# Second expert biases added behind a row's tiles, activation functions and polynomials over other steps, another order of up, down and turns

## What was changed

The second biases (b2, weighted by the shares) of rows 0 to 3 are no longer added by GpSimd in steps 61 to 64 but behind the loop, each after both tiles of its row; those of rows 4 to 6 too come after their tiles, and row 7's comes before its tiles, in the order 0, 1, 2, 3, 7, 4, 5, 6. They read one table of all three b2 rows, loaded after the scores of the last item. The output store of a row waits for its second bias. The up weights of some chunks are split a step earlier or later, and tiles 0 to 5 go up one step earlier (60 to 65). `apply(0)` to `apply(5)`, all in step 64 before, are two each in steps 63, 64 and 65 (the last two between the two evacuations of step 65). The polynomials of rows 4 and 5 are spread by thirds over steps 64 to 66 and the head of the tail; `turn(0)` and `turn(1)` move into step 66. Scratch for the late polynomials moves, and the tail's order changes on ScalarE, VectorE and TensorE.

```diff
@@ -113,11 +113,11 @@
...
         (at(-4), "Q", b, 2), (at(-3), "Q", b, 3)] + [
-        (-1 if early else s - 1 + r, "O", a, r) for r in range(REP)] + [
-        (s + 3 + r, "O", b, r) for r in range(REP)]
-
-
-UP_STEPS = ((53, 54, 55, 55), (56, 57, 58, 59), (52, 54, 59, 60))
+        (-1 if early else s - 1 + r - (u == 7 and r > 1), "O", a, r) for r in range(REP)] + [
+        (s + 3 + r + (u == 7 and r == 0), "O", b, r) for r in range(REP)]
+
+
+UP_STEPS = ((52, 53, 54, 55), (57, 58, 58, 59), (52, 54, 59, 59))
 DOWN_STEPS = {0: (63, 63, 64, 64), 2: (64, 64, 65, 65), 1: (LAST, LAST, LAST, LAST)}
@@ -148,9 +148,12 @@
...
+B2_ROWS = (0, 1, 2, 3, 7, 4, 5, 6)
+
+
 TILES = TOP * B
-UPS_AT = {61 + u: (u,) for u in range(6)}
+UPS_AT = {60 + u: (u,) for u in range(6)}
 SLOTS = 4
@@ -261,9 +264,8 @@
...
         spare = sb("spare", KT * B * P, at=at_hT + 4 * KT * B * P)
-        b2_sum = [spare[:, NE * B * P + HB * P:(NE + 1) * B * P], sb("b2_sum", C, at=at_QT)[:]]
+        b2_sum = sb("b2_sum", C, at=at_QT)
         spare_v = spare[:].rearrange("p (k b t) -> p k b t", k=KT, b=B)
-        late_prep = [sb(f"late_prep_{i}", C, at=at_KT + 4 * i * C) for i in range(2)]
         late_h2 = [sb(f"late_h2_{i}", C, at=at_pT + 4 * i * C) for i in range(2)]
@@ -428,12 +430,12 @@
...
                 return square[:].rearrange("p (k t) -> p k t", k=KT)
-            return (late_prep if r % 2 == 0 else probs)[0][:].rearrange("p (k t) -> p k t", k=KT)
+            return probs[0][:].rearrange("p (k t) -> p k t", k=KT) if r % 2 else spare_v[:, :, 7]
...
                 return even[:].rearrange("p (k t) -> p k t", k=KT)
-            return (late_prep if r % 2 == 0 else probs)[1][:].rearrange("p (k t) -> p k t", k=KT)
+            return probs[1][:].rearrange("p (k t) -> p k t", k=KT) if r % 2 else spare_v[:, :, 6]
@@ -504,17 +506,15 @@
...
                 load(i)
-            sp.wait_ge(s_piece, len(PIECES))
-            for e in range(NE):
-                sp.dma_start(spare_v[:, e, HB:], b2[e].rearrange("(b t) -> b t", t=P).partition_broadcast(P)).then_inc(s_b2_first, 16)
             for i in range(UPS_READY, APART):
...
                 sp.dma_start(raw_cols(i), source(*CHUNKS[i][1:])).then_inc(s_apart[i - APART], 16)
-            sp.wait_ge(s_poly, B - 1)
+            sp.wait_ge(s_S, ITEMS)
             sp.dma_start(b2_bc[:], b2.rearrange("e c -> (e c)").partition_broadcast(P)).then_inc(s_b2, 16)
             for r in range(B):
+                sp.wait_ge(s_b2_sum, B2_ROWS.index(r) + 1)
                 sp.wait_ge(s_moe, TOP * (r + 1))
@@ -606,7 +606,7 @@
...
                 if r == HB:
-                    act.wait_ge(s_S, ITEMS)
+                    act.wait_ge(s_piece, len(PIECES))
                 if r == HB + 1:
@@ -630,6 +630,8 @@
...
                     act.wait_ge(s_h2T, r - HB + 1)
+                if r == HB:
+                    act.wait_ge(s_applied, 2 * 6)
                 from_ = bank(NUMBER["H", r, 0] % RING if r < HB else H_BANKS[r % 2])
@@ -678,6 +680,9 @@
...
                     act.copy(by_head(oT_hi[:]), by_half(bank(PV_BANK))).then_inc(s_oT_hi, 1)
+                if n == 65:
+                    apply(4)
+                    apply(5)
                 if live(n - 2):
@@ -721,10 +726,13 @@
...
                     route_exp(0)
+                if n == 63:
+                    apply(0)
+                    apply(1)
                 if n == 64:
                     terms(4)
-                    for i in range(0, 6):
-                        apply(i)
+                    apply(2)
+                    apply(3)
                 if n == 65:
@@ -733,25 +741,27 @@
...
                         apply(i)
+            a_hi(0)
+            a_hi(1)
             for i in range(APART, len(CHUNKS)):
                 split_hi(i)
+            h2T_evacuate(4)
             terms(7)
-            a_hi(0)
-            a_hi(1)
-            h2T_evacuate(4)
             h2T_evacuate(5)
-            h2T_evacuate(6)
+            a_hi(2)
             for i in range(12, 16):
                 apply(i)
-            a_hi(2)
+            a_hi(3)
+            h2T_evacuate(6)
             apply(16)
             apply(17)
-            a_hi(3)
+            a_hi(4)
             h2T_evacuate(7)
-            a_hi(4)
-            for i in range(18, 24):
+            apply(18)
+            apply(19)
+            a_hi(5)
+            for i in range(20, 24):
                 apply(i)
-            a_hi(5)
             a_hi(6)
@@ -881,8 +891,6 @@
...
                 dve.wait_ge(s_h2_hi, r + 1)
-                if r == HB:
-                    dve.wait_ge(s_b2_sum, HB)
                 from_ = bank(NUMBER["H", r, 0] % RING if r < HB else H_BANKS[r % 2])
@@ -984,7 +992,10 @@
...
                 dve.wait_ge(s_down, u + 1)
-                dve.wait_ge(s_b2_sum, r + 1)
+                if u % (TOP * HB) == 0:
+                    dve.wait_ge(s_share, u // (TOP * HB) + 1)
+                if r == B - 1:
+                    dve.wait_ge(s_b2_sum, B2_ROWS.index(r) + 1)
                 if u > 0:
@@ -1005,6 +1016,8 @@
...
                                       ALU.subtract).then_inc(s_oT_lo, 1)
+                if n == 65:
+                    poly_third(4, 1)
                 if live(n - 2):
@@ -1056,10 +1069,10 @@
...
                     route_experts(0)
+                if live(n):
+                    invert(n)
                 if n == LOGIT_STEP + 3:
                     route_shares(0)
-                if live(n):
-                    invert(n)
                 for r in turned_in(n):
@@ -1068,40 +1081,44 @@
...
                     add_b1(u)
-                if n in (65, 66):
-                    for i in range(3):
-                        poly_third(n - 61, i)
+                if n == 64:
+                    poly_third(4, 0)
+                if n == 65:
+                    poly_third(4, 2)
+                if n == 66:
+                    poly_third(5, 0)
+                    poly_third(5, 1)
             add_item(63)
+            poly_third(5, 2)
+            a_lo(0)
+            a_lo(1)
             poly_third(6, 0)
-            add_b1(5)
+            h2T_evacuate(4)
             poly_third(6, 1)
...
             poly_third(6, 2)
-            a_lo(0)
-            a_lo(1)
-            h2T_evacuate(4)
-            add_b1(7)
             h2T_evacuate(5)
             poly_third(7, 0)
+            a_lo(2)
             poly_third(7, 1)
+            add_b1(7)
+            add_expert(0)
             h2T_evacuate(6)
-            add_expert(0)
-            a_lo(2)
             poly_third(7, 2)
+            a_lo(3)
             add_expert(1)
-            a_lo(3)
+            a_lo(4)
+            add_expert(2)
             h2T_evacuate(7)
-            add_expert(2)
-            a_lo(4)
+            a_lo(5)
+            add_expert(3)
             gate_evacuate(1)
-            add_expert(3)
-            a_lo(5)
+            a_lo(6)
             route_logits(1)
...
             add_expert(4)
-            a_lo(6)
+            a_lo(7)
             add_expert(5)
-            a_lo(7)
             route_shares(1)
@@ -1192,25 +1209,22 @@
...
             def add_b2(r):
-                half = r // HB
-                if r == 0:
-                    pool.wait_ge(s_b2_first, 16 * NE)
-                    pool.wait_ge(s_poly, HB)
-                if r == HB:
+                done = B2_ROWS.index(r)
+                if done == 0:
                     pool.wait_ge(s_b2, 16)
-                    pool.wait_ge(s_poly, B)
-                pool.wait_ge(s_share, half + 1)
+                pool.wait_ge(s_share, r // HB + 1)
+                pool.wait_ge(s_poly, B) if r == B - 1 else pool.wait_ge(s_moe, TOP * (r + 1))
                 row = acc[:, r * C:(r + 1) * C]
...
                     e = load_chosen(pool, u)
-                    b2_row = b2_bc[:, bass.ds(e * C, C)] if half else spare[:, bass.ds(e * (B * P) + HB * P, C)]
-                    link(pool.tensor_tensor(b2_sum[half], b2_row, shares[:, u:u + 1].to_broadcast([P, C]), ALU.mult))
-                    ins = pool.tensor_tensor(row, row, b2_sum[half], ALU.add)
+                    link(pool.tensor_tensor(b2_sum[:], b2_bc[:, bass.ds(e * C, C)], shares[:, u:u + 1].to_broadcast([P, C]),
+                                            ALU.mult))
+                    ins = pool.tensor_tensor(row, row, b2_sum[:], ALU.add)
                     if u % TOP == 0:
...
                         ins.then_inc(s_b2_sum, 1)
-                        pool.wait_ge(s_b2_sum, r + 1)
+                        pool.wait_ge(s_b2_sum, done + 1)
@@ -1234,11 +1248,9 @@
...
                     add_bo((2, 3, 6, 7).index(n))
-                if 61 <= n < 61 + HB:
-                    add_b2(n - 61)
             for i in range(APART, len(CHUNKS)):
                 split_lo(i)
-            for r in range(HB, B):
+            for r in B2_ROWS:
                 add_b2(r)
@@ -1514,28 +1526,29 @@
...
                     values(n - 2)
+                if n == 66:
```

(18 more changed lines are left out.)

## The computation

```python
x = x + attn(cond(x, itok, W, b, lora_As, lora_Bs), Wq, Wk, Wv, Wo, bo)
x = x + ffn(poly(x, coeffs), gate_w, gate_b, w1, b1, w2, b2)

cond(x):  x @ W.T + b + 2 * (x @ A[itok]) @ B[itok]          # rank 16, one adapter per batch row
attn(x):  32 query heads of 128, 8 key/value groups, rope, causal softmax, @ Wo + bo
poly(x):  c0 + c1 x + ... + c7 x^7                           # elementwise
ffn(h):
  ratio = mean|h[text]| / (mean|h[vision]| + 1e-8)           # per batch row
  scores = softmax(concat[h, ratio] @ gate_w + gate_b)       # 3 experts, per token
  top_val, top_idx = top_k(scores, 2); top_val /= sum
  act = [tanh, exact gelu, silu]
  for i in 0, 1:
    e = top_idx[batch row, token 0, i]                       # one expert pair per batch row
    out += top_val[..., i] * (act[e](h @ w1[e] + b1[e]) @ w2[e] + b2[e])
```

## The kernel as it stood

| what | before |
|---|---|
| median of 3 runs (lowest to highest) | 743.76 us (743.15 to 745.18) |
| the profiled execution's own time, its span | 743.39 us, 741.4 us |
| TensorE matmul busy | 712.9 us, 96% of the span |
| TensorE weight load busy | 600.8 us, 81% |
| VectorE busy | 418.9 us, 57% |
| ScalarE busy | 456.0 us, 62% |
| GpSimd busy | 513.0 us, 69% |
| chain that ended last | TensorE 86%, VectorE 5%, issue 2%, SyncE queue 2%, ScalarE 2% |

### One profiled run, no edit

One profiled execution on the slowest core, in us unless ns is written; L12 is line 12 of the kernel. 1 busy time (PEld: TensorE's weight loads), 2 busy tenths in 40 slices (PEclk: granted clock), 3 DMA queues, 4 the chain that ended last, 5 costly groups with the idle time before them and its releaser, 6 DMA issues.

```text
span 741.4 us, 12203 instructions
## 1 busy us (share of the span) xinstructions
PE 712.9 (96%) x3669; PEld 600.8 (81%) x3669; DVE 418.9 (57%) x969; ACT 456.0 (62%) x1244; POOL 513.0 (69%) x489
## 2 busy tenths in 40 slices
PE   5999999999999999999999999999999898879998
PEld 4788888888888888888888888888878776657886
DVE  2643555555555555465555567677467654986333
ACT  4445665656766775666566767777576557546453
POOL 4568789768777987785469648876997778920630
PEclk9999999999999999999999999999999999789999
DMA  7624012102221322221001101121342331210001
GB/s 205 189 70 170 10 29 58 58 15 57 72 73 47 94 73 80 64 75 40 30 28 57 44 29 58 43 71 58 100 108 93 97 93 46 79 43 30 30 15 42
DMA packets 52944, 49.59 MB, mean 67 GB/s; under 512 B 4418, under 2 KB 39122, under 8 KB 52882
## 3 DMA queue, kind: packets, MB, share of 16 engines
q1 hardware_dynamic: 52162, 47.97, 22.0%
q10 hardware_dynamic: 432, 0.59, 0.3%
q0 software_dynamic: 288, 0.27, 0.1%
HBM read 46.72 MB, written 2.10 MB: 66 GB/s over the span
## 4 chain that ended last, share of the span: by engine, by line
PE 86%; DVE 5%; issue 2%; SPq 2%; ACT 2%; POOL 1%; DMA 1%; DVEq 0%; ACTq 0%
PE psum L1249 21%; PE psum L1250 21%; PE psum L1251 21%; PE psum L1375 7%; PE psum L1444 3%; PE psum L1445 3%; PE psum L1446 3%; PE psum L1361 2%; PE psum L1358 1%; PE psum L1472 1%; DMA angles<-c_sin 1%; POOL W_lo L1142 0%; SPq L472 0%; DVE late_prep L875 0%; DMA raw<-in_L_ffn_w 0%
## 5 line engine op out<-in xcount | busy, mean ns | idle before, releaser
L1142 POOL TENSOR_TENSOR W_lo<-raw,W_hi 128x512 fp32r<-128x512 f32 x132 | 171.8, 1323 | 15.0 <-ACT W_hi L570 15.0
L709 ACT ACTIVATE probs<-probs,neg_max 128x64 f32<-128x64 f32 (+1 forms) x256 | 93.0, 364 | 135.9 <-DVE neg_max L1032 135.9
L1223 POOL TENSOR_TENSOR probs<-probs,row_inv 128x128 f32<-128x128 f32 (+1 forms) x128 | 62.1, 506 | 122.7 <-DVE row_inv L861 122.5
L1249 PE MATMUL psum<-hT_hi,W_hi 128*128 128x512 f32 x320 | 129.9, 406 | 0.0
L1251 PE MATMUL psum<-hT_hi,W_lo 128*128 128x512 f32 x320 | 125.3, 392 | 0.0
L1250 PE MATMUL psum<-hT_lo,W_hi 128*128 128x512 f32 x320 | 125.2, 391 | 0.0
L1249 PE MATMUL psum<-W_hi,oT_hi 128*128 128x512 f32 x256 | 103.0, 402 | 11.0 <-DVE oT_lo L1006 8.7
L1172 POOL TENSOR_TENSOR rot_s<-rot_s,tables 128x512 f32<-128x512 f32 x80 | 103.2, 1290 | 6.1 <-ACT rot_s L599 5.6
L1250 PE MATMUL psum<-W_lo,oT_hi 128*128 128x512 f32 x256 | 101.6, 397 | 0.0
L1251 PE MATMUL psum<-W_hi,oT_lo 128*128 128x512 f32 x256 | 101.2, 395 | 0.0
L999 DVE TENSOR_TENSOR acc<-psum,acc 128x512 f32<-128x512 f32 x64 | 43.9, 686 | 81.8 <-PE psum L1251 81.8
(11 more groups left out here) (209 smaller groups left out, 1513.1 us busy)
## 6 DMA issues: line engine op xcount, KB each, us to landing
raw<-in_L_attn_Wq SPq DMA_DIRECT2D x48, 256.0 KB, 2.8
raw<-in_L_attn_Wo SPq DMA_DIRECT2D x48, 256.0 KB, 2.8
raw<-in_L_ffn_w SPq DMA_DIRECT2D x20, 256.0 KB, 2.8
raw<-in_L_attn_Wk SPq DMA_DIRECT2D x12, 256.0 KB, 2.8
raw<-in_L_attn_Wv SPq DMA_DIRECT2D x12, 256.0 KB, 2.9
acc<-in_x SPq DMA_DIRECT2D x4, 512.0 KB, 5.3
out<-acc SPq DMA_DIRECT2D x8, 256.0 KB, 2.0
b_bc<-in_L_ffn_b SPq DMA_DIRECT2D x2, 768.0 KB, 4.3
```

What stands on the lines that cost most here:

```text
L709: ins = act.activation(part, part, ACT.Exp, bias=neg_max[:, col:col + 1], accum_out=row_sum[:, col:col + 1])
L1142: pool.tensor_tensor(packed_view(lo, kind), split_view(raw_of(i), kind), packed_view(hi.bitcast(F32), kind), ALU.subtract).then_inc(s_lo, 1)
L1223: ins = pool.tensor_tensor(part, part, inv[:, :, th:th + 1].to_broadcast([P, 2, (th + 1) * H64]), ALU.mult)
L1249: pe.matmul(to, s_h, m_h, start=first and i == 0, stop=False)
```

## Measured

Run time stayed within half a per cent, up by 0.45%.

The changed kernel takes 747.21 us (median of 5 runs, 745.68 to 747.85) against 744.31 us before (5 runs): a ratio of 1.0045, 95% interval [1.0031, 1.006], so it is slower by about 3 us. The profiled execution took 745.68 us with a span of 744.0 us, the shortest of the five; in the others the mean granted clock was 0.985 to 0.987 where it was 0.990 here.

The account below looks back on a forecast made before the run. The prediction took TensorE to bound the kernel and summed 743.8 - 18.5 + 4 + 2 + 2 = 733.3 us; with the give-backs rounded up it took 732.5 us, between 725 and 740.

Parts of the forecast that it names:

- the first: Opening step: in the stretch the change touches, 620 to 660 us, TensorE is not kept fed, idle 11.2 us together.
- The prediction's own way to end slower: First down product waits 12 us plus 3 us low clock, last biases run 5.3 us past last tile: 745.6 us; slower 0.10.
- 18.5 us are lost: From 620 us on: 11.2 us of TensorE idle time and 7.3 us of missing clock, up to 18.5 us to be had.
- no longer hold up the attention output: Two TensorE waits for the split attention output, 3.47 and 2.75 us, were expected to go.
- the wait for the transposes: TensorE's third gap, 4.95 us, for the split transposes of the polynomial; most of it was expected to go.
- The price of the first down product: Behind the last output product: waiting for four low weight halves, 4 us of waiting and 2 us of low clock.
- The wait behind the second routing: Gate and logits come later, so a down product may wait for the routing, some 2 us with its clock.
- Row 6's bias: At the kernel's end: four GpSimd operations of about 1.3 us, ending just before the last tile.

## Review

### Why the prediction was wrong

The prediction was 732.5 us, 725 to 740; measured were 747.21 us, slower than before by 0.45%.

**Main cause.** Count as lost TensorE's idle time and its busy time times the missing clock. By that the changed kernel won 9.6 us where the prediction looked, from 620 to 670 us, and gave 7.2 us of it back through two small edits 30 to 100 us earlier: a fifth weight chunk in step 52, and the routing's shares (the two weights of each token's experts, a chain of small VectorE operations) moved behind the softmax's reciprocal in step 58. With these two put back and nothing else, the kernel took 740.06 us, a ratio of 0.995 [0.9934, 0.9967] to the kernel before: 7.1 us less than as changed, and the loss was a gain. Smaller losses behind the loop took the rest: with the up product of tile 7 ahead of the first down product, tile 4's addition ahead of the second routing and row 6's bias ahead of its tiles as well, the kernel took 732.85 us.

**The step that failed** was the first: the prediction took the stretch from 620 us on for the one that the change touches, and let its sum begin there. The diff changes a table of steps that begins at step 52 and the order of two calls in the attention loop; both were read as side matters, and neither has a term in the sum. The five chunks cost 4.6 us of waiting and 2.2 us of low clock, since there are four buffers for raw weights and the fifth chunk can be loaded only after GpSimd has split the first, and ScalarE waits for it ahead of the attention output. The shares cost a wait of 2.9 us, where TensorE had waited 2.20 us before, as their small VectorE operations ran beside a GpSimd that the reciprocal had just set free: 6.4 us where they take 2.2 us when GpSimd is still waiting. The prediction's own way to end slower, weight halves held up by a crowded ScalarE and biases that run 5.3 us past the last tile, is not what made it slower: the two cost 6.7 and 1.5 us and not the 15 and 5.3 us put down for them.

**The two are coupled.** With the chunk alone put back the time fell by 3.0 us, not by the 6.8 us that had been lost in step 52. TensorE was 0.8 us further on when the routing of step 58 began (the output product started 0.84 us before the reciprocal, against 0.04 us), so its wait there grew from 2.9 to 3.7 us, and the clock behind it fell from 0.91 to 0.83: 2.0 us more lost. Another 1.3 us went to a lower clock behind the first down product's wait, itself no longer than before, for which no run shows a reason. With the shares put back too, the wait in that place was 0.18 us, and another 4.1 us came.

**What was right.** That 18.5 us are lost from 620 to 670 us, that the activation functions and polynomials, spread over several steps, no longer hold up the attention output (waits of 3.47 and 2.75 us before, of 1.10 and 0.20 us after), and that the wait for the transposes goes. The price of the first down product, 4 us of waiting and 2 of clock, came out at 5.7 and 1.0 us: the sum was near, but the wait was longer, since the four weight halves took 6.32 us and not 5.3, and ScalarE began its casts 3.0 us after the last output product (644.0 to 646.97 us), busy with activation functions and the first two `a_hi`.

**What was too small.** The wait behind the second routing, put at 2 us, was 3.0 us; with tile 4's addition ahead of the routing it was 1.2 us, and the kernel 0.32% faster than as changed. Row 6's bias was to end just before the last tile. It ended at 740.51 us, 0.5 us behind the last tile's addition (740.02); the last store went out at 741.0 us, 1.0 us after that addition where it was 0.03 us before. The span ended 4.0 us after the addition, against 2.5 us. Of this 1.5 us, 1.0 us is the later store; the last store's landing was no shorter in the kernels with row 6's bias moved forward (the span ends 3.4 to 3.5 us after the addition), and why it lands later than before stays open.

**The sum, corrected.** -9.6 us from 620 to 670 us (the first down product in it), +3.0 at tile 6, +7.2 from 520 to 600 us, +1.5 at the end: +2.1 us, beside spans of 744.0 and 741.4 us, 2.6 us apart. That 732.85 us with all five edits lies at the forecast is partly chance: it holds shorter waits than the forecast allowed for, 2.9 instead of 4 us at the first down product.

**Left open.** Row 6's bias was not tried alone, nor the shares alone. With all five edits the first down product still waits 2.9 us for the last weight halves. They cannot be split before the last output product has read the places they go to, but that product is over 2.95 us before ScalarE's first cast there as well (635.69 and 638.64 us); casts ahead of the first two `a_hi` and the activation functions, which might take away most of this wait, were not tried.

### What to carry to other kernels

Before you price the stretch that a change is about, list every table and every order of calls that the diff alters, and find for each the step where it first acts; here waits put in upstream took back 7.2 of the 9.6 us won. Count the loads of each step against the buffers: one more than the ring holds makes the engine that consumes them wait, in mid-step, for the engine that frees them. Chains of small VectorE operations are better placed where GpSimd is waiting, and it pays to try the waits of a pipeline together, since the first one mended can lengthen the next, as here.

### What the runs showed of the hardware

VectorE operations of 128x4 elements lasted 0.15 to 0.18 us with GpSimd idle, and 0.97 and 1.20 us for single ones beside GpSimd operations of 1.26 us; reductions to 128x4 and reciprocals of that size, in the same chain, kept their 0.13 to 0.18 us. So the chain of 13 operations went from 2.2 to 6.4 us beside an engine whose results it does not use.

The price of a wait was not its length alone. The same wait of tile 6, 3.0 us in the profiled execution of the changed kernel and 3.1 us in that with the up product of tile 7 moved (747.54 us, against its median of 744.22), was followed by full speed in the one and by the half clock (0.50, the lower level) in the other. Windows behind it, of the changed kernel:

```profile
686.00:688.00 2.00, 2.00 (x9) 1.68 (x10) 1.83 (x10) 0.00 (x0) 0.19 (x1) 1.00 0.00 0
688.00:690.00 2.00, 2.00 (x11) 1.65 (x10) 1.93 (x3) 0.00 (x0) 1.92 (x2) 1.00 0.00 0
```

and with the up product moved:

```profile
686.00:688.00 2.00, 2.00 (x6) 1.60 (x5) 1.79 (x9) 0.00 (x0) 1.05 (x1) 0.50 0.00 0
688.00:690.00 2.00, 2.00 (x6) 1.52 (x6) 1.71 (x5) 0.00 (x0) 1.28 (x1) 0.50 0.00 0
690.00:692.00 2.00, 2.00 (x9) 1.60 (x8) 0.75 (x1) 0.00 (x0) 1.88 (x2) 0.76 0.00 0
```

From 685 to 692 us this costs that execution about 3 us (2 us x 0.50 twice, 2 us x 0.24, and about half a microsecond ahead of them). It is a likely reason, not a shown one, why executions of one kernel spread by 2 us here: those of the changed kernel, with spans of 744.0 to 746.2 us, had mean clocks of 0.990 down to 0.985.
